# Softplus and silu as single ScalarE functions, and the input projections and convolutions placed earlier, in a two-layer scan and MLP kernel

### What is the reference?

```python
x = jnp.einsum('bld,ed->bel', ctx, in_proj_w)              # 256 inner channels
xc = causal_depthwise_conv(x, conv_w)                      # 4 taps
u = silu(xc + conv_b)
dt_low, Bm, Cm = split(einsum('bdl,ed->bel', u, x_proj_w)) # 8, 16, 16 rows
delta = softplus(einsum('brl,dr->bdl', dt_low, dt_proj_w) + dt_proj_b)
A = -exp(A_log)                                            # 16 states
# for every token t, every channel and every state:
state = state * exp(delta_t * A) + (delta_t * u_t) * B_t
y_t = sum over states of state * C_t
y = (y + D * u) * silu(layernorm(x_residual))
x_residual += tanh(g) * y
```

### Which lines change?

- Softplus is one ScalarE activation (`ACT.Softplus`), and u and the gate's z are one `ACT.Silu` each. The VectorE operations of both go, and `delta` and `u` are no longer held at half or double scale.
- The preparation has three steps (rows; delta; du). Input projection (`i`) and convolution (`c`) are steps of their own for each half. Those of phases 0 and 1 stand before the first scan, those of phases 2 and 3 inside the scan of phase 0. The rest of the preparation of phase 1 stands in scan steps 0 to 2.
- `u` and the projected input have buffers for each phase. Both halves of the context are loaded at the start.
- The second half of phase 1's convolution moves from TensorE to VectorE.
- The order string is new throughout; its later part has the same steps as before in a slightly different order, without the convolution steps.

```diff
-PREPS = 7
+PREPS = 3
 def conv_halves(ph):
-    return range(NJ) if ph else range(1)
+    return range(NJ) if ph > 1 else range(1)
...
-p0.0 p0.1 p0.2 p0.3 z0.0 p0.4 z0.1 z0.2 z0.3 p0.5 p0.6 z0.4 lead0 s0.0 s0.1 s1.0 s1.1 s2.0 s2.1 s3.0 s3.1 s4.0
-   s4.1 s5.0 s5.1 s6.0 s6.1 s7.0 s7.1 p1.0 s8.0 s8.1 s9.0 s9.1 s10.0 s10.1 s11.0 s11.1 p1.1 s12.0 s12.1 p1.2
-   p1.3 s13.0 s13.1 s14.0 s14.1 s15.0 p1.4 s15.1 gate0.0 gate0.1 p1.5 p1.6 lead1 gate0.2 gate0.3 x1.0 s16.0
-   s16.1 x1.1 s17.0 x1.2 p2.0 s17.1 s18.0 x1.3
-up1.0 tanh1.0 mul1.0 x1.4 s18.1 s19.0 cb1.0 s19.1 z1.0
+i0.0 i0.1 c0.0 c0.1 i1.0 i1.1 p0.0 p0.1 z0.0 c1.0 z0.1 z0.2 z0.3 c1.1 p0.2 lead0 s0.0 s0.1 p1.0 s1.0 p1.1 s1.1
+   s2.0 p1.2 s2.1 s3.0 s3.1 s4.0 s4.1 i2.0 s5.0 s5.1 c2.0 i2.1 s6.0 s6.1 s7.0 s7.1 c2.1 i3.0 s8.0 s8.1 s9.0 s9.1
+   c3.0 i3.1 s10.0 s10.1 s11.0 s11.1 c3.1 s12.0 s12.1 s13.0 s13.1 s14.0 s14.1 s15.0 s15.1 lead1 gate0.0 gate0.1
+   gate0.2 gate0.3 s16.0 x1.0 s16.1 x1.1 s17.0 s17.1 x1.2 s18.0 x1.3
+up1.0 tanh1.0 mul1.0 x1.4 s18.1 cb1.0 s19.0 s19.1 z1.0 z1.1
...
@@ TensorE @@
+            def inp(ph, j):
+                ly, pj = ph // 2, 2 * ph + j
...
+                nc.tensor.matmul(passing((pj, "in"), xs_ready, pj + 1)[:, :], in_sb[:, ly, j * P:(j + 1) * P],
+                                 ctx_sb[:, ph % 2, :], start=True, stop=True).then_inc(xin_ready, 1)
+            def conv(ph, j):
+                if j not in conv_halves(ph):
+                    return
...
+                nc.tensor.matmul(xc[:, :], taps[ly][:, j, DC - 1, :], xin, start=True, stop=False)
...
+                for d in range(1, DC):
+                    mm = nc.tensor.matmul(to[:, :, d:L], taps[ly][:, j, DC - 1 - d, :], xin[:, :, 0:L - d],
+                                          start=False, stop=(d == DC - 1))
+                mm.then_inc(xc_ready, 1)
@@ ScalarE @@
+            def conv(ph, j):
+                ly = ph // 2
+                if j not in conv_halves(ph):
+                    act.wait_ge(conv_done, ph + 1)
+                    nc.scalar.activation(u_of[ph][:, j, :], acc_of[ph][:, j, :], ACT.Silu).then_inc(u_ready, 1)
+                    return
+                act.wait_ge(xc_ready, conv_count(ph, j))
+                nc.scalar.activation(u_of[ph][:, j, :], PB[bank_of[2 * ph + j, "conv"]][:, :], ACT.Silu,
+                                     bias=ev[:, ly, j, CB:CB + 1]).then_inc(u_ready, 1)
...
-                        nc.scalar.activation(sig[:, j, :], v, ACT.Abs, bias=ev[:, ly, j, DB:DB + 1]).then_inc(abs_ready, 1)
-                        nc.scalar.activation(delta[:, ph % 2, j, :, :].rearrange("p b l -> p (b l)"), v, ACT.Relu,
-                                             bias=ev[:, ly, j, DB:DB + 1]).then_inc(sp_read, 1)
-                    for j in range(NJ):
-                        act.wait_ge(abs_ready, 2 * ph + j + 1)
-                        nc.scalar.activation(sig[:, j, :], sig[:, j, :], ACT.Exp, scale=-1.0).then_inc(exp_ready, 1)
-                    for j in range(NJ):
-                        act.wait_ge(exp_ready, 2 * ph + j + 1)
-                        nc.scalar.activation(onep[:, j, :], sig[:, j, :], ACT.Identity, bias=1.0)
-                        nc.scalar.activation(acc[:, j, :, :].rearrange("p b l -> p (b l)"), sig[:, j, :], ACT.Ln,
-                                             bias=1.0).then_inc(soft_ready, 1)
+                        nc.scalar.activation(delta[:, ph % 2, j, :], PB[bank_of[pj, "dt"]][:, :], ACT.Softplus,
+                                             bias=ev[:, ly, j, DB:DB + 1]).then_inc(delta_ready, 1)
...
-                nc.scalar.activation(zt[:, :, :], xn[:, :, :], ACT.Tanh, scale=0.5).then_inc(zth_ready, 1)
+                nc.scalar.activation(zt[:, :, :], xn[:, :, :], ACT.Silu).then_inc(zs_ready, 1)
@@ VectorE @@
+            def conv(ph, j):
+                if j in conv_halves(ph):
+                    return
...
+                for d in range(1, DC):
+                    ins = nc.vector.scalar_tensor_tensor(to[:, :, d:L], xin[:, :, 0:L - d], ev[:, ly, j, DC - 1 - d:DC - d],
+                                                         to[:, :, d:L], ALU.mult, ALU.add)
...
-                    nc.vector.scalar_tensor_tensor(both(u2), sig[:, :, :].rearrange("p j t -> p (j t)"), 1.0, both(acc),
-                                                   ALU.add, ALU.mult).then_inc(u_ready, 2)
...
-                    nc.vector.tensor_tensor(both(delta[:, ph % 2]), both(delta[:, ph % 2]), both(acc), ALU.add)
-                    w = onep[:, :, :].rearrange("p j t -> p (j t)")
-                    link(nc.vector.scalar_tensor_tensor(w, w, 1.0, sig[:, :, :].rearrange("p j t -> p (j t)"),
-                                                        ALU.subtract, ALU.subtract))
...
-                    nc.vector.tensor_tensor(both(delta[:, ph % 2]), both(delta[:, ph % 2]),
-                                            onep[:, :, :].rearrange("p j t -> p (j t)"), ALU.subtract).then_inc(delta_ready, 2)
...
+                    nc.vector.tensor_tensor(both(du[:, ph % 2]), both(u_of[ph]), both(delta[:, ph % 2]),
+                                            ALU.mult).then_inc(du_ready, 2)
...
-                elif st == 4:
-                    dve.wait_ge(zth_ready, ph + 1)
-                    nc.vector.scalar_tensor_tensor(zt[:, :, :].rearrange("p q l -> p (q l)"),
-                                                   zt[:, :, :].rearrange("p q l -> p (q l)"), 1.0,
-                                                   xn[:, :, :].rearrange("p q l -> p (q l)"),
-                                                   ALU.add, ALU.mult).then_inc(zs_ready, 1)
```

More of the change, by code:

```diff
@@ new lines @@
+up1.0 tanh1.0 mul1.0 x1.4 s18.1 cb1.0 s19.0 s19.1 z1.0 z1.1
+up1.1 tanh1.1 mul1.1 cb1.1
+up1.2 tanh1.2 s20.0 down1.0 s20.1 s21.0 s21.1 mul1.2 cb1.2 s22.0 down1.1
+up1.3 s22.1 s23.0 tanh1.3 down1.2 s23.1 mul1.3 cb1.3
+up1.4 tanh1.4 s24.0 s24.1 mul1.4 cb1.4 p2.0 s25.0 s25.1
+up1.5 z1.2 tanh1.5 unpack0 s26.0 s26.1 mul1.5 cb1.5 p2.1 down1.3 down1.4 deq0
+up1.6 tanh1.6 s27.0 s27.1 mul1.6 cb1.6
+up1.7 down1.5 tanh1.7 s28.0 s28.1 z1.3 mul1.7 cb1.7
+up1.8 down1.6 tanh1.8 p2.2 unpack1 s29.0 mul1.8 down1.7 cb1.8 deq1 s29.1 s30.0 s30.1 s31.0
@@ new lines @@
+up1.9 tanh1.9 s31.1 down1.8 mul1.9 lead2 cb1.9 gate1.0
+up1.10 s32.0 tanh1.10 down1.9 s32.1 s33.0 gate1.1 mul1.10 cb1.10 s33.1 gate1.2 gate1.3
+up1.11 down1.10 tanh1.11 mul1.11 cb1.11 x2.0 s34.0 s34.1 s35.0 x2.1 down1.11 s35.1 s36.0
+up1.12 tanh1.12 s36.1 s37.0 x2.2 mul1.12 s37.1 x2.3 cb1.12
+up2.0 tanh2.0 mul2.0 x2.4 down1.12 cb2.0 post1.0 post1.1
+up2.1 tanh2.1 unpack2 s38.0 mul2.1 cb2.1
+up2.2 tanh2.2 s38.1 s39.0 down2.0 mul2.2 s39.1 s40.0 down2.1 cb2.2 deq2
+up2.3 tanh2.3 s40.1 s41.0 unpack4 mul2.3 down2.2 z2.0 cb2.3
@@ new lines @@
+up2.4 z2.1 tanh2.4 p3.0 mul2.4 cb2.4 down2.3 z2.2 deq4
+up2.5 tanh2.5 s41.1 s42.0 mul2.5 s42.1 cb2.5 p3.1
+up2.6 tanh2.6 s43.0 s43.1 down2.4 unpack3 mul2.6 down2.5 cb2.6 deq3 p3.2 z2.3
+up2.7 tanh2.7 mul2.7 down2.6 cb2.7
+up2.8 down2.7 tanh2.8 s44.0 s44.1 s45.0 s45.1 mul2.8 cb2.8 s46.0 s46.1 s47.0 down2.8
+up2.9 s47.1 tanh2.9 mul2.9 lead3 gate2.0 s48.0 cb2.9
+up2.10 tanh2.10 gate2.1 down2.9 s48.1 s49.0 mul2.10 s49.1 gate2.2 cb2.10
+up2.11 gate2.3 tanh2.11 mul2.11 cb2.11 x3.0 s50.0 s50.1 x3.1 split26
@@ new lines @@
+up2.12 s51.0 s51.1 tanh2.12 s52.0 s52.1 down2.10 mul2.12 cb2.12 unpack8 s53.0 split27 s53.1 s54.0 down2.11
+up3.0 down2.12 deq8 tanh3.0 mul3.0 post2.0 post2.1 split28
+up3.1 tanh3.1 unpack5 s54.1 down3.0 mul3.1 deq5 split29
+up3.2 tanh3.2 down3.1 s55.0 s55.1 mul3.2 unpack9 split30
+up3.3 tanh3.3 down3.2 deq9 mul3.3 split31
+up3.4 tanh3.4 s56.0 mul3.4 down3.3 split32
+up3.5 s56.1 tanh3.5 z3.0 z3.1 unpack6 z3.2 mul3.5 down3.4 deq6 split33
+up3.6 down3.5 s57.0 s57.1 tanh3.6 z3.3 unpack10 s58.0 s58.1 mul3.6 split34
@@ L161 @@
+up3.7 down3.6 deq10 tanh3.7 mul3.7 split35
+up3.8 tanh3.8 down3.7 unpack7 s59.0 mul3.8 deq7 split36
+up3.9 tanh3.9 s59.1 s60.0 mul3.9 s60.1 split37
+up3.10 tanh3.10 down3.8 down3.9 unpack11 s61.0 mul3.10 deq11 split38
+up3.11 tanh3.11 down3.10 s61.1 down3.11 mul3.11 split39 s62.0 s62.1 s63.0 s63.1
+up3.12 tanh3.12 gate3.0 mul3.12 split40
+up3.13 tanh3.13 gate3.1 mul3.13 split41 gate3.2 gate3.3
+up3.14 tanh3.14 mul3.14 split42 down3.12 down3.13 down3.14 x4.0 x4.1
 up3.15 tanh3.15 mul3.15 split43
-up4.0 tanh4.0 down3.15 mul4.0 post3.0 post3.1 split44 dsplit4.0
@@ L176 @@
-up4.14 tanh4.14 down4.13 mul4.14 dsplit4.14
-up4.15 tanh4.15 mul4.15 down4.14 down4.15 dsplit4.15 post4.0 post4.1
+up4.12 tanh4.12 mul4.12 split56 down4.11 dsplit4.12
+up4.13 tanh4.13 down4.12 mul4.13 split57 dsplit4.13
+up4.14 tanh4.14 mul4.14 dsplit4.14 down4.13
+up4.15 down4.14 tanh4.15 mul4.15 down4.15 dsplit4.15 post4.0 post4.1
 """
 def plan():
-    short = {"s": "scan", "p": "prep", "x": "pre"}
+    short = {"s": "scan", "p": "prep", "x": "pre", "i": "inp", "c": "conv"}
     order = []
@@ L190, in plan, with in_order @@
     return order
+def in_order(order):
```

(84 more changed lines are left out.)

221 lines of the change are left out of this document (48 added, 173 removed).

### Where does the old version spend its time?

One profiled execution on the slowest core, in us unless ns is written; L12 is line 12 of the kernel. 1 busy time (PEld: TensorE's weight loads), 2 busy tenths in 40 slices (PEclk: granted clock), 3 DMA queues, 4 the chain that ended last, 5 costly groups with the idle time before them and its releaser, 6 DMA issues. The chain is left out here.

```text
span 572.2 us, 5105 instructions
## 1 busy us (share of the span) xinstructions
PE 504.6 (88%) x1426; PEld 259.3 (45%) x1426; DVE 425.6 (74%) x535; ACT 296.6 (52%) x499; POOL 300.9 (53%) x271
## 2 busy tenths in 40 slices
PE   5618889369999999999999989989998899999995
PEld 2203233144444344443444334435564555688883
DVE  3288987787878799996968699898789794244442
ACT  2584645544345744343344833544877772455552
POOL 0126773264756348571634368786467664264541
PEclk9657999859999999999999999998999999999999
DMA  7900000151223425230232143232233500010001
GB/s 218 330 18 1 1 1 5 39 181 38 73 73 96 112 75 146 73 100 30 60 89 67 48 127 112 74 97 69 73 103 116 137 15 0 1 37 2 0 1 37
DMA packets 26045, 41.14 MB, mean 72 GB/s; under 512 B 4425, under 2 KB 10233, under 8 KB 26017
## 3 DMA queue, kind: packets, MB, share of 16 engines
q1 hardware_dynamic: 26016, 40.82, 23.9%
HBM read 39.56 MB, written 1.25 MB: 71 GB/s over the span
## 5 line engine op out<-in xcount | busy, mean ns | idle before, releaser
L912 POOL TENSOR_TENSOR hC<-hs,Cs 128x512 f32<-128x512 f32 x128 | 182.9, 1444 | 97.2 <-DVE hs L1089 56.3
L1089 DVE TENSOR_TENSOR_SCAN hs<-dA,dBu 128x512 f32<-128x512 f32 x128 | 151.7, 1213 | 10.3 <-ACT dA L753 3.5
L521 PE MATMUL Y<-hC,id_sb 128*128 128x512 f32 x256 | 121.3, 602 | 0.0
L753 ACT ACTIVATE dA<-delta,nA 128x510 f32<-128x510 f32 x128 | 86.6, 687 | 59.8 <-DVE hs L1089 57.2
L605 PE MATMUL PB<-xT,wr 128*128 128x512 f32 x384 | 100.4, 411 | 5.3 <-DVE act_t L1195 2.0
L601 PE MATMUL PB<-xF,w_sb 128*128 128x512 f32 (+1 forms) x208 | 95.9, 604 | 3.5 <-DVE xT L1139 1.3
L605 PEld LDWEIGHTS PB<-xT,wr 128*128 128x128 f32 x384 | 73.0, 192 | 28.3 <-issue 7.2
L646 PE MATMUL DN<-act_t,w_sb 128*128 128x512 f32 (+1 forms) x168 | 78.9, 599 | 0.4 <-DVE act_t L1195 0.4
L521 PEld LDWEIGHTS Y<-hC,id_sb 128*128 128x128 f32 x256 | 47.3, 191 | 56.5 <-issue 50.9
L942 POOL TENSOR_TENSOR act_t<-thf,cbs 128x512 f32<-128x512 f32 (+1 forms) x26 | 38.8, 1492 | 60.2 <-ACT cbs L859 53.6
L1082 DVE TENSOR_TENSOR dBu<-du,Bs 128x1024 f32<-128x1024 f32 x48 | 68.4, 1424 | 1.2 <-DMA Bs<-rows 1.0
(11 more groups left out here) (134 smaller groups left out, 572.9 us busy)
## 6 DMA issues: line engine op xcount, KB each, us to landing
Bs<-rows SPq DMA_DIRECT2D x48, 256.0 KB, 3.6
Cs<-rows SPq DMA_DIRECT2D x48, 256.0 KB, 3.4
w_sb<-in_w1T SPq DMA_DIRECT2D x1, 1584.0 KB, 10.7
w_sb<-in_w3T SPq DMA_DIRECT2D x1, 1584.0 KB, 14.1
w_sb<-in_w2T SPq DMA_DIRECT2D x1, 1536.0 KB, 17.4
sp_q<-in_ctxT SPq DMA_DIRECT2D x4, 256.0 KB, 2.6
x_sb<-in_x SPq DMA_DIRECT2D x1, 1024.0 KB, 7.1
pk<-in_pkG SPq DMA_DIRECT2D x4, 256.0 KB, 2.6
```

Of the source, the lines that this page charges most:

```text
L521: nc.tensor.matmul(Y[j][:, :], id_sb[:, :], hC[:, j, s % RC, :], start=False, stop=(n == DS - 1)).then_inc(y_done[j], 1)
L753: nc.scalar.activation(dA[j][:, :].rearrange("p (b l) -> p b l", b=HB)[:, :, 1:L], delta[:, ph % 2, j, :, 1:L], ACT.Exp, scale=nA[:, ph // ...
L912: nc.gpsimd.tensor_tensor(hC[:, j, s % RC, :], hs[:, s % RH, j, :], Cs[:, s % RBC, :], ALU.mult).then_inc(hc_ready, 1)
L1089: nc.vector.tensor_tensor_scan(hs[:, s % RH, j, :], dA[j][:, :], dBu[:, s % RU, j, :], 0.0, ALU.mult, ALU.add).then_inc(h_ready, 1)
```

### How long did it take before?

| | us |
|---|---|
| time, median of 3 runs | 574.11 (572.69 to 574.55) |
| the profiled execution's own time | 574.03 |
| span of the profile | 572.2 |
| TensorE matmul busy | 504.6 (88% of the span) |
| VectorE busy | 425.6 (74%) |
| ScalarE busy | 296.6 (52%) |
| GpSimd busy | 300.9 (53%) |
| mean granted TensorE clock | 0.948 of full |

### What did the forecast say?

TensorE was taken to bound the kernel from about 128 us on. The sum: 574.1 - 19 (TensorE work removed) - 4 - 2 (earlier starts) + 3 (given back) = 552 us, with 8 chances in 10 for 542 to 563.

### What happened to the run time?

Faster: a run takes 3.5% less time than it did.

| | before | after |
|---|---|---|
| time, median, us | 574.1 (572.69 to 574.55) | 553.86 (551.88 to 555.44) |
| span of the profiled execution, us | 572.2 | 550.1 |
| TensorE matmul busy, us | 504.6 | 504.1 |
| VectorE busy, us | 425.6 | 399.4 |
| ScalarE busy, us | 296.6 | 294.8 |

The ratio of after to before is 0.965, with a 95% interval of 0.9611 to 0.9688: faster by 3.5%. The span fell by 22.1 us while TensorE's busy time stayed, so what went is TensorE's idle time: 67.6 us before, 46.0 us after.

What follows compares the result with a forecast made beforehand.

Steps and rivals of the forecast that it cites:

- the moved TensorE work: Full feed-forward stretch and just ahead of it: four convolution halves (14 us) and two input projections removed, some 19 us together.
- earlier starts: Ahead of the feed-forward: about 4 us between the scans of phases 0 and 1, some 2 us before the first scan.
- First scan 2 us earlier: Start-up: the first scan should begin some 2 us earlier.
- 4 us between the scans: Between the scans of phases 0 and 1: VectorE's softplus and du, with the gate's residual waiting behind, give about 4 us.
- Some 3 us given back in the scan of phase 0: Scan of phase 0: moved convolutions in TensorE's small gaps and silu table loads, perhaps 1 us per half; 3 us lost.
- About 16 us out of the stretch after the first up matmul: Feed-forward, where TensorE is full: four convolution halves, 14 us, and phase 3's input projection, about 1.9 us, go.
- adds little: Later phases: shorter VectorE work adds little, as TensorE bounds there; no size given.
- The rival that the forecast named: Phase 0's scan costs 25 us more, later scans set the feed-forward, removed matmuls turn idle: about 580 us; slower: 0.04.

### Why was the prediction right on the total and wrong on its parts?

The main cause of the measured gain is the single ScalarE functions, not the moved TensorE work. With the functions alone, in the old order, the kernel took 559.9 us against 573.2 us before on the same chip, 13.3 us less; the change as a whole took 553.9 us against 574.1 us. The early preparation and convolutions add some 6 us on top of the functions, and by themselves, with softplus and silu built from several operations, they gave 576.5 us, 3.3 us slower than before, at the order tried. So the two parts don't simply add up: the placement pays only with the shorter operations. The forecast was 552 us, so the total was right; of its sum, 6 us were earlier starts, which the functions bring, and 16 us, net, the moved TensorE work. That split is what failed: the runs give 13.3 us and some 6 us. That the total fitted is in part luck, as the first was put too low and the second too high.

Point by point, by the profiled spans (572.2 to 550.1 us, 22.1 us less):

- First scan 2 us earlier: 3.0 us measured (37.6 to 34.6 us). Under it lie 6.1 us from the functions, as the kernel with these alone shows (31.5 us), and 3.1 us given back by phase 1's convolution, which now stands ahead of the scan: ScalarE, which runs in order, waits 4.91 us for it before the normalisation, as TensorE runs it at the low clock (6.9 us of matmuls for a half that takes 3.7 us later on). The step that failed is the size of the functions' part: the softplus chain held up the normalisation and the gate's function behind it on ScalarE. That moved TensorE work would delay the start wasn't in the sum.
- 4 us between the scans: right. With the functions alone the time from the end of phase 0's scan to the first up matmul fell from 27.1 to 23.4 us. In the changed kernel it is 19.0 us, the input projection of 3.76 us at the low clock being gone too, as forecast.
- Some 3 us given back in the scan of phase 0: right in size, 3.4 us (64.0 to 67.4 us; 68.9 us in a second profile), and half wrong in cause. The forecast named TensorE's small gaps and the table loads of silu, with perhaps 1 us for each of four halves. The eight loads taken away, with Tanh for Silu, left the scan at 67.1 us and the time at 553.3 us, though the first scan then started 1.5 us later for a load that the gate's Silu needed anew; two of the four convolution halves taken out of the scan, with their loads, brought it to 64.9 us. TensorE, busy for 20.00 of 20 us there, sets it, and ScalarE's in-order wait for the convolution hands this on to the decays. With the loads VectorE's stop was 1.1 us longer at the first half and the same at the three others.
- About 16 us out of the stretch after the first up matmul (14 us of convolutions and 1.9 us of projection; with the 3.76 us ahead of it the moved work adds up to 19.7 us, which the sum took as 19): the stretch fell by 14.4 us, but 5.5 us of this came with the functions alone (443.5 to 438.0 us). The forecast had said of the shorter VectorE work in the later phases that it "adds little"; about 2 us of the 5.5 lie ahead of the feed-forward of k = 3 (254.8 to 252.7 us), where TensorE's idle time fell from 8.8 to 6.2 us, and 3 us in it, which the clock accounts for (below). The 36 TensorE instructions less, 15.8 us at 0.44 us each, brought only 8.9 us (438.0 to 429.1 us).
- Of the missing 7 us, most shows as longer matmuls: TensorE's busy time in that stretch fell by 9.7 us (418.3 to 408.6 us), not by 15.8. The granted clock there was 0.96 to 0.98 up to the first up matmul of k = 3 in every kernel with early convolutions, and 0.99 and 1.00 in the two without. In the first profile of the changed kernel it was at 0.50 for 6 us at 252 us and for 3 us at 344 us. Why there are more such falls isn't settled, nor is it shown that the moved convolutions bring them. Two spare matmuls put ahead of the last down tile of k = 1 gave 556.9 us against 554.6 us on the same chip; they left the gap at which the clock had fallen, and it fell there again. The Trainium skill, "TensorE: Matmul & The Clock Gate", Part 1, has it that activity releases the throttle. The first profile agrees so far as its two falls lie at a gap of TensorE of 1.18 us and behind one of 1.12 us; in a second profile of the same kernel the clock stayed at 1.00 across the first of these gaps. That gaps of this size are the cause is not shown.
- About 3 us of the functions' 5.5 us lie between the first up matmul of k = 3 and the last down matmul of that part (115.1 to 112.0 us). There the clock went from 0.97 to 1.00, and TensorE's busy time for the same 351 instructions fell by 3.5 us (108.4 to 104.8 us), so this is the clock and not fewer waits. Whether the functions bring the higher clock or it is the luck of one execution isn't separated.
- What the move is worth beside the functions was also tested from the other side: with only phase 3's convolutions put back late, the stretch from the first up matmul on grew by 7.8 us, phase 0's scan shrank by 2.5 us, and the time was 555.8 us. Moving that half is worth between nothing and about 5 us.

The rival that the forecast named, a scan of phase 0 that becomes a chain of table loads and full TensorE queues, came about only in its full TensorE queues, and cost 3.4 us and not 25; nor did the removed matmuls turn into idle time, as TensorE's idle time in the stretch after the first up matmul stayed at 20 to 22 us.

### What carries over to other kernels?

Before crediting a gain to work moved off the bounding engine, price each part of the change alone: a total that fits may be the sum of two terms that are both wrong. Look at every in-order engine in the start-up and between stages: there, an engine that is only half busy over the span, as ScalarE is here, can still set when the next stage starts. In the start-up here one function in place of five ScalarE and three VectorE operations, with the shorter silu, brought the first scan forward by 6.1 us. Work moved from a full stretch into one with small gaps earns the difference of the two places, 7.8 us less 2.5 us for half of the convolutions here, and the in-order engine that waits for its result can feel it first.

### What did the runs show of the hardware that was not expected?

- ScalarE's table load of 1.28 us mostly ran ahead of the wait of the activation that needs it, and so was hidden where the operand came later: in the changed kernel a load ends at 22.43 us and its Silu then waits 4.91 us for TensorE, and eight loads in the scan of phase 0, 10.3 us of ScalarE, changed the length of that scan by 0.3 us. It isn't always so: with the functions alone the load at 14.34 us itself started only after a wait of 2.20 us for the convolution. The Trainium skill, "ScalarE activation tables: per-element evaluation and per-set limits", "What a function is on this engine", states 1283 ns for one load and the same instruction cost whatever the table. The traces agree, with a mean of 1283 ns and 0.69 us for Silu, Softplus and Tanh alike on a 128x512 operand from PSUM with a bias.
- The granted clock of one and the same kernel falls to half at different places in different executions: at 252 to 258 us in one profile, at about 244 to 247 us in the other.
